# Shared cross-attention: two key tiles weighed in every second step, between the two score products

**Profile.** The page is one execution under the profiler, slowest core; times in us unless marked ns, Lnnn a source line. Parts: engine busy times, 40 slices in busy tenths (PEclk is TensorE's granted clock), DMA queues, the critical chain, the costliest instruction groups (busy, mean ns, idle before and its releaser), DMA issues. The chain is left out here.

```text
span 2275.0 us, 40898 instructions
## 1 busy us (share of the span) xinstructions
PE 2119.2 (93%) x16434; PEld 1471.2 (65%) x16434; DVE 1308.7 (58%) x2298; ACT 998.3 (44%) x1870; POOL 333.2 (15%) x376
## 2 busy tenths in 40 slices
PE   7999999999999988999998899969999999796895
PEld 4777777777777764555554688835555545545795
DVE  4566566666666645555553334457777763766554
ACT  2555555555555553433342011126666663525121
POOL 3322232223223200000000000050000001000331
PEclk9999999999999999999999869979999999898898
DMA  8777777877787631000001212141111101114212
GB/s 246 172 169 183 181 186 168 184 180 165 178 183 195 136 78 35 12 6 6 6 1 43 95 62 88 57 115 25 25 37 31 32 13 41 40 19 178 106 47 79
DMA packets 103119, 216.24 MB, mean 95 GB/s; under 512 B 58626, under 2 KB 67979, under 8 KB 97556
## 3 DMA queue, kind: packets, MB, share of 16 engines
q1 hardware_dynamic: 99620, 204.78, 36.2%
q0 software_dynamic: 2208, 6.03, 0.9%
q10 hardware_dynamic: 1104, 2.82, 0.5%
HBM read 91.15 MB, written 15.20 MB: 47 GB/s over the span
## 5 line engine op out<-in xcount | busy, mean ns | idle before, releaser
L1189 DVE TENSOR_REDUCE L_xattn_maxima<-L_xattn_scores 128x1 f32<-128x800 f32 (+1 forms) x256 | 253.8, 991 | 202.3 <-PE L_xattn_scores L1100 201.6
L1267 ACT ACTIVATE L_xattn_probs_t<-L_xattn_turned 128x640 f32<-128x640 f32 (+1 forms) x256 | 220.9, 863 | 228.5 <-PE L_xattn_turned L1112 228.5
L2154 DVE TENSOR_REDUCE shared_half_maxima<-shared_ring 128x1 f32<-128x578 f32 (+1 forms) x251 | 244.3, 990 | 89.9 <-PE shared_ring L2060 86.9
L1279 ACT ACTIVATE L_xattn_probs<-L_xattn_scores,L_xattn_maxima 128x800 f32<-128x800 f32 (+1 forms) x256 | 235.7, 926 | 119.7 <-DVE L_xattn_maxima L1192 119.7
L2234 ACT ACTIVATE shared_exps<-shared_scores 128x512 f32<-128x512 f32 (+1 forms) x416 | 225.7, 594 | 123.5 <-PE shared_scores L2081 122.9
L1112 PEld LDWEIGHTS L_xattn_turned<-ident,L_xattn_probs 128*128 128x128 f32 x1664 | 188.7, 141 | 80.2 <-issue 62.6
L1112 PE MATMUL L_xattn_turned<-ident,L_xattn_probs 128*128 128x128 f32 x1664 | 228.3, 275 | 10.2 <-ACT L_xattn_probs_t L1267 8.5
L1100 PE MATMUL L_xattn_scores<-L_xattn_k_stack,L_xattn_q_stack 128*128 128x400 f32 (+1 forms) x512 | 156.8, 387 | 9.4 <-DMA L_xattn_k_stack<-L_xattn_k_part 4.9
L2081 PE MATMUL shared_scores<-shared_q,shared_k 128*128 128x512 f32 (+1 forms) x416 | 154.6, 449 | 0.1
L2060 PE MATMUL shared_ring<-shared_k,shared_q 128*128 128x512 f32 x502 | 135.3, 368 | 11.0 <-DMA shared_q<-q_scratch 6.5
L698 POOL CAST cross_k_part<-L_xattn_k_part 128x400 fp32r<-128x400 f32 (+1 forms) x128 | 66.4, 519 | 464.7 <-DVE L_xattn_k_part L772 464.7
(11 more groups left out here) (410 smaller groups left out, 3499.6 us busy)
## 6 DMA issues: line engine op xcount, KB each, us to landing
L_xattn_k_stack<-cross_k_part SPq DMA_DIRECT2D x252, 200.2 KB, 4.2
L_xattn_k_stack<-L_xattn_k_part SPq DMA_DIRECT2D x252, 200.2 KB, 4.3
L_xattn_ctx<-in_ctx_t SPq DMA_DIRECT2D x8, 1602.0 KB, 8.1
ffn_task<-in_ffn_task SPq DMA_DIRECT2D x12, 1024.0 KB, 5.1
cross_ctx<-in_ctx_t SPq DMA_DIRECT2D x7, 1602.0 KB, 7.9
experts_w_in<-in_expert_in SPq DMA_DIRECT2D x8, 1024.0 KB, 11.9
shared_k<-k_scratch SPq DMA_DIRECT2D x64, 100.1 KB, 3.3
k_scratch<-L_xattn_shared_part SPq DMA_DIRECT2D x128, 32.0 KB, 1.7
```

Of the source, the lines that this page charges most:

```text
L1189: nc.vector.reduce_max(maxima[n % 2][:, half:half + 1], cols, axis=AX).then_inc(halves_maxed, 1)
L1267: nc.scalar.activation(probs_t[:, t:t + m, p * P:(p + 1) * P], turned_tiles[:, 0:m, :], ACT.Copy).then_inc(turned_moved, 1)
L1279: nc.scalar.activation(probs[n % 2][:, lo:hi], half_scores[half], ACT.Exp, bias=maxima[n % 2][:, 2:3], scale=SCALE, accum_out=sums[n // GR ...
L2154: nc.vector.reduce_max(half_maxima[:, n, half:half + 1], found[:, 0:HALF_STARTS[half + 1] - HALF_STARTS[half]], axis=AX).then_inc(ring_max ...
```

**Timings so far.**

| what | value |
|---|---|
| median of three runs | 2282.15 us (2277.67 to 2284.04) |
| the profiled execution, its own time | 2276.89 us |
| span of the profiled execution | 2275.0 us |
| mean granted clock of TensorE | 0.957 of full speed |
| TensorE busy over the span (matmuls) | 2119.2 us (93%) |
| VectorE, ScalarE busy over the span | 1308.7 us (58%), 998.3 us (44%) |
| 1600 to 1800 us, inside this stage: TensorE busy | 200.0 us of 200, granted clock 1.00 |
| the same: VectorE, ScalarE busy | 150.5 us, 128.5 us |
| shared scores, 416 matmuls (L2081) | 154.6 us busy, mean 449 ns |
| shared ring, 502 matmuls (L2060) | 135.3 us busy, mean 368 ns |
| shared weighing, 1664 matmuls (L2095) | 133.3 us busy, mean 392 ns |
| exponents, 416 (L2234) | 225.7 us busy, mean 594 ns |
| maxima of the ring, 251 (L2154) | 244.3 us busy, mean 990 ns |

**Computes.**

```python
def _L1_xattn_ref(q, k, v, Wq, bq, Wk, bk, Wv, bv, Wo, bo):
    N_HEADS = 16
    B, S, D = q.shape
    H = N_HEADS
    dk = D // H
    scale = dk ** (-0.5)
    qh = (q @ Wq.T + bq).reshape(B, S, H, dk).transpose(0, 2, 1, 3)
    kh = k @ Wk.T + bk
    vh = v @ Wv.T + bv
    scores = jnp.einsum('bhqd,bkd->bhqk', qh, kh) * scale
    weights = jax.nn.softmax(scores, axis=-1)
    ctx = jnp.einsum('bhqk,bkd->bhqd', weights, vh)
    ctx = ctx.transpose(0, 2, 1, 3).reshape(B, S, D)
    return ctx @ Wo.T + bo
```

**Patch.** Two tiles are weighed in every second step (the odd ones, counted through all batches), the tiles of three and two steps back, and between the step's two score products. In the other steps ring units stand before and behind the second score product. The exponents have five buffers instead of two. The 16 ring units of a batch are spread anew: two in each step without weighing, and one in three or four of the others. Their key columns are cut at 0, 400, 800, 1200, 1602 rather than at multiples of 512, so that both units of a pair have about 800 columns, side by side around the border of the two banks. The maxima are turned in step 8 instead of 7, and the two turns of the finished batch in steps 4 and 6 instead of 2 and 4.

```diff
--- before.py
+++ after.py
@@ -1901,12 +1901,27 @@
     COLUMN_TILES = 4
     TILE_COLS = HEADS * SEQ // COLUMN_TILES
     BUFFERS = SHARED_BUFFERS
-    HALF_STARTS = (0, A_COLS, EVEN_KEYS)
-
-    RING_STEPS = {-6: 1, -5: 1, -4: 1, -3: 2, -2: 1, -1: 1, 0: 1, 1: 2, 2: 1, 3: 1, 4: 1, 5: 2, 6: 1}
-    assert sum(RING_STEPS.values()) == RING_UNITS
-    units_before = {t: sum(n for s, n in RING_STEPS.items() if s < t) for t in RING_STEPS}
-    MAXIMA_STEP, FIRST_TURN_STEP, SECOND_TURN_STEP = 7, 2, 4
+    EXP_BUFFERS = 5
+
+    LEAD = 6
+
+    def weighing_step(n):
+
+        return n % 2 == 1
+
+    def ring_counts(b):
+
+        start = KEY_TILES * (b - 1)
+        extra = (-3, 3) if start % 2 == 0 else (-4, -2, 2, 4)
+        counts = {s: int(s in extra) if weighing_step(start + s) else 2 for s in range(-LEAD, LEAD + 1)}
+        assert sum(counts.values()) == RING_UNITS
+        return counts
+
+    def units_before(b, step):
+
+        return sum(n for s, n in ring_counts(b).items() if s < step)
+
+    MAXIMA_STEP, FIRST_TURN_STEP, SECOND_TURN_STEP = 8, 4, 6
 
     with ExitStack() as stack:
         def sb(name, shape, dtype=F32):
@@ -1915,7 +1930,7 @@
         def sem(name):
             return core.sem(stack, f"shared_{name}")
 
-        exps = [sb(f"exps{i}", [P, HEADS * SEQ]) for i in range(2)]
+        exps = [sb(f"exps{i}", [P, HEADS * SEQ]) for i in range(EXP_BUFFERS)]
         half_maxima = sb("half_maxima", [P, PAIRS, 2])
         maxima = sb("maxima", [P, PAIRS])
         max_rows = sb("max_rows", [PAIRS, P], F32R)
@@ -1933,6 +1948,11 @@
 
             places = (ring[:, 0:2, :], ring[:, 2:4, :], scores[:])
             return places[(i + 1) % 3 if b == 0 else i % 2]
+
+        def ring_columns(b, i):
+
+            low, middle, high = SCORE_CUTS[2 * (i % 2):2 * (i % 2) + 3]
+            return ring_banks(b, i).rearrange("p b n -> p (b n)")[:, BANK - (middle - low):BANK + high - middle]
 
         queries_ready = sem("queries_ready")
         high_ready = sem("high_ready")
@@ -1964,11 +1984,11 @@
 
             found = []
             for ahead, step in ((1, t), (2, t - KEY_TILES)):
-                if step in RING_STEPS and b + ahead < BATCH:
-                    found += [(b + ahead, units_before[step] + i) for i in range(RING_STEPS[step])]
+                if -LEAD <= step <= LEAD and b + ahead < BATCH:
+                    found += [(b + ahead, units_before(b + ahead, step) + i) for i in range(ring_counts(b + ahead)[step])]
             return found
 
-        early_units = [(1, i) for i in range(units_before[0])]
+        early_units = [(1, i) for i in range(units_before(1, 0))]
 
         with core.block() as block:
             @block.sync
@@ -2054,12 +2074,12 @@
                         pe.wait_ge(ring_maxed, u - 2)
                     if b > 0:
                         pe.wait_ge(ring_maxed, u - 1)
-                    banks = ring_banks(b, i)
-                    for s in K_STARTS[2 * half:2 * half + 2]:
-                        w = min(BANK, EVEN_KEYS - s)
-                        last = nc.tensor.matmul(banks[:, s // BANK - 2 * half, 0:w],
+                    columns = ring_columns(b, i)
+                    first = SCORE_CUTS[2 * half]
+                    for s, e in (SCORE_CUTS[2 * half:2 * half + 2], SCORE_CUTS[2 * half + 1:2 * half + 3]):
+                        last = nc.tensor.matmul(columns[:, s - first:e - first],
                                                 q[slot][:, 2 * n:2 * n + 2, :].rearrange("r h q -> r (h q)"),
-                                                k[slot][:, s:s + w], start=True, stop=True)
+                                                k[slot][:, s:e], start=True, stop=True)
                     last.then_inc(ring_filled, 1)
 
                 def turn_maxima(b):
@@ -2069,18 +2089,17 @@
                         pe.wait_ge(heads_ready, b - 1)
                     nc.tensor.transpose(weighed[b % 2][0:PAIRS, 0, 0:P], maxima[:], core.ident[:]).then_inc(maxima_turned, 1)
 
-                def score(b, t):
+                def score(b, t, h):
                     slot = b % BUFFERS
                     m = P if t < KEY_TILES - 1 else LAST_KEYS
-                    for h in range(2):
-                        n = 2 * (KEY_TILES * b + t) + h
-                        if t == 0 and h == 0:
-                            pe.wait_ge(max_row_set[slot], 16 * PAIRS * (b // BUFFERS + 1))
-                        if n >= 2:
-                            pe.wait_ge(exps_done, n - 1)
-                        nc.tensor.matmul(scores[0:m, h, :], k[slot][:, t * P:t * P + m],
-                                         q[slot][:, h * 8:(h + 1) * 8, :].rearrange("r h q -> r (h q)"),
-                                         start=True, stop=True).then_inc(scored, 1)
+                    n = 2 * (KEY_TILES * b + t) + h
+                    if t == 0 and h == 0:
+                        pe.wait_ge(max_row_set[slot], 16 * PAIRS * (b // BUFFERS + 1))
+                    if n >= 2:
+                        pe.wait_ge(exps_done, n - 1)
+                    nc.tensor.matmul(scores[0:m, h, :], k[slot][:, t * P:t * P + m],
+                                     q[slot][:, h * 8:(h + 1) * 8, :].rearrange("r h q -> r (h q)"),
+                                     start=True, stop=True).then_inc(scored, 1)
 
                 def weigh(b, t):
                     m = P if t < KEY_TILES - 1 else LAST_KEYS
@@ -2093,7 +2112,7 @@
                         pe.wait_ge(maxima_moved, b + 1)
                     for c in range(COLUMN_TILES):
                         last = nc.tensor.matmul(weighed[b % 2][32 * c:32 * (c + 1), 0, 0:TILE_COLS], v[0:m, b, t, :],
-                                                exps[n % 2][0:m, c * TILE_COLS:(c + 1) * TILE_COLS],
+                                                exps[n % EXP_BUFFERS][0:m, c * TILE_COLS:(c + 1) * TILE_COLS],
                                                 start=t == 0, stop=t == KEY_TILES - 1, skip_group_check=True)
                     last.then_inc(tile_weighed, 1)
 
@@ -2111,13 +2130,22 @@
 
                 def batch(b):
                     for t in range(KEY_TILES):
-                        score(b, t)
-                        for unit in ring_steps(b, t):
-                            fill_ring(*unit)
-                        if t > 0:
-                            weigh(b, t - 1)
-                        elif b > 0:
-                            weigh(b - 1, KEY_TILES - 1)
+                        step = KEY_TILES * b + t
+                        units = ring_steps(b, t)
+                        score(b, t, 0)
+                        if weighing_step(step):
+                            for n in (step - 3, step - 2):
+                                if n >= 0:
+                                    weigh(*divmod(n, KEY_TILES))
+                            score(b, t, 1)
+                            for unit in units:
+                                fill_ring(*unit)
+                        else:
+                            for unit in units[:1]:
+                                fill_ring(*unit)
+                            score(b, t, 1)
+                            for unit in units[1:]:
+                                fill_ring(*unit)
                         if t == FIRST_TURN_STEP and b > 0:
                             first_turn(b - 1)
                         if t == SECOND_TURN_STEP and b > 0:
@@ -2139,7 +2167,9 @@
                     fill_ring(*unit)
                 for b in range(BATCH):
                     batch(b)
-                weigh(BATCH - 1, KEY_TILES - 1)
+                assert KEY_TILES * BATCH % 2 == 0
+                for t in (KEY_TILES - 2, KEY_TILES - 1):
+                    weigh(BATCH - 1, t)
                 first_turn(BATCH - 1)
                 second_turn(BATCH - 1)
 
@@ -2150,9 +2180,7 @@
                     dve.wait_ge(ring_filled, RING_UNITS * b + i + 1)
                     if i == 0 and b > 0:
                         dve.wait_ge(maxima_ready, b)
-                    found = ring_banks(b, i).rearrange("p b n -> p (b n)")
-                    nc.vector.reduce_max(half_maxima[:, n, half:half + 1], found[:, 0:HALF_STARTS[half + 1] - HALF_STARTS[half]],
-                                         axis=AX).then_inc(ring_maxed, 1)
+                    nc.vector.reduce_max(half_maxima[:, n, half:half + 1], ring_columns(b, i), axis=AX).then_inc(ring_maxed, 1)
 
                 def combine_maxima(b):
                     dve.wait_ge(ring_maxed, RING_UNITS * (b + 1))
@@ -2187,7 +2215,7 @@
 
                 def batch(b):
                     for t in range(KEY_TILES):
-                        if t == 1 and b > 0:
+                        if t == FIRST_TURN_STEP - 1 and b > 0:
                             move_heads(b - 1)
                         if t == FIRST_TURN_STEP + 1 and b > 0:
                             divide(b - 1)
@@ -2227,11 +2255,11 @@
                     for t in range(KEY_TILES):
```

(6 more changed lines are left out.)

**Forecast.** The prediction took TensorE to set the pace in shared attention. Saving 2.7 us less 1.8 us given back leaves 0.9 us a batch, about 14 us in 16 batches: 2267 us, range 2240 to 2288 us.

**Outcome.** Run time stayed within half a per cent, up by 0.32%.

The changed kernel takes 2289.24 us (median; 2281.51 to 2295.32 us), the kernel before, run beside it, 2282.84 us. The ratio is 1.0032 with a 95% interval of 1.0023 to 1.0042: slower by 0.3%, 6.4 us. The profiled execution after took 2290.55 us, its span is 2288.7 us and its mean granted clock 0.956.

The account below looks back on a forecast made before the run.

Parts of the forecast that it names:

- "At most 6.5 x 0.41 = 2.7 us a batch": Shared attention on TensorE: weighing every second step makes 6.5 fewer changes each way per batch, saving at most 2.7 us.
- "0.8 us a batch" for VectorE's ring: Loss of 0.8 us a batch: VectorE busy about 17 us, two ring places, units arriving in bursts of two and three.
- "0.5 us" for ScalarE's exponents: Loss of 0.5 us: the second exponent (0.59 us) starts behind two weighings, and the next step's second score product waits.
- "0.5 us" for the later row of maxima: Loss of 0.5 us: maxima turned one step later need 6.8 us to land, with about 6.3 us left.
- 2.7 - 1.8 = 0.9 us gained: Net gain per batch in shared attention: saving of 2.7 us less 1.8 us given back, about 14 us in 16 batches.
- The strongest way to the other side: Every batch waits 3.5 us, not 1.3, for VectorE's ring and maxima transfers: loses 1.3 us a batch, 2303 us; slower 0.13.

**Why the prediction was wrong.**

The prediction was 2267 us (2240 to 2288), faster with a chance of 0.70; measured were 2289.24 us, slower by 6.4 us.

**The main cause.** Weighing two tiles at once saves TensorE time, but in the new order it waits for two engines that it had hardly waited for, and it waits longer than it saves. Two steps, from one weighing to the next, have two or three ring units (a unit is half of the products that VectorE reduces to the maxima of one pair of heads; the ring has places for two units). Where they have three, TensorE waits for VectorE: the third unit needs the place of the first, which comes free 1.84 us after the first one's filling began, and the two steps take 3.74 us. Where they have two, it waits for ScalarE: the score product behind the two weighings, with its exponent, holds its bank for 1.19 us, TensorE has too little to do until then, and the two steps take 3.22 us. Two kernels that leave work out show the size. With VectorE reducing 400 of about 800 columns of each unit and ScalarE taking the exponent of 128 of 512 columns of each bank, a batch of the changed kernel fell from 22.75 to 20.80 us, by 1.95 us (the shorter reductions alone brought 0.93, the shorter exponents alone 1.07). The same shortening took only 0.15 us off a batch of the kernel before, 22.31 to 22.16 us. So the change brought at least 1.95 - 0.15 = 1.80 us of waiting a batch, and with both engines' work short its order saves 22.16 - 20.80 = 1.36 us. The difference is the 0.44 us by which a batch became longer; the kernel became 6.4 us slower. With one tile weighed in every step and all else of the change kept, the kernel took 2284.5 us, like the kernel before (2284.41 us).

**"At most 6.5 x 0.41 = 2.7 us a batch" are saved by halving the changes to and from the weighing.** The direction held, but the forecast took this upper bound in full, and that is the step that failed: 1.36 us a batch arrived. With the two engines' work made short, two steps with two units took 3.20 us in the old order and 2.89 us in the new one, 0.31 us less and not 0.41. For 6.5 pairs that is 2.0 us a batch, an estimate. The rest fits the waits that the changed kernel still had in that run: from 1540 to 1850 us its weight loads waited 8.2 us for the ring and 7.8 us for the row of maxima, in about 14.9 batches at most 0.55 and 0.52 us a batch. What the other 0.1 us of each pair went into is open. The Trainium skill, TensorEngine Tiling (Array Packing), in its section Key Properties, says that changing the tiling mode drains TensorE; this agrees with the 0.41 us that weight loads stood idle behind every weighing, before and after, also where the exponents took 0.28 us instead of 0.6.

**"0.8 us a batch" for VectorE's ring.** The size was about right: with the reductions alone shortened a batch became 0.93 us shorter.

**"0.5 us" for ScalarE's exponents.** This term was too small by half: with the exponents alone shortened a batch became 1.07 us shorter. The prediction named the right product, but took the delay for a small one. The sum that it should have made is that of the loop through one bank: score product to exponent 0.54 us, exponent 0.60, and 0.05 to the next product, 1.19 us, against the one ring unit and two score products that TensorE streams in the meantime (800 and 2 x 512 columns, 0.76 us at 2.4 GHz, an estimate). The last batch, which has no ring units, shows this wait alone. Before, from its timeline (two steps, 1879.18 to 1881.91, 2.73 us):

```profile
1879.18 0.16 PEld L2095 LDWEIGHTS shared_weighed<-shared_exps,shared_v 128*32 128x32 f32 x8 [0.24 <-issue]
...
1880.67 0.16 PEld L2095 LDWEIGHTS shared_weighed<-shared_exps,shared_v 128*32 128x32 f32 x8 [0.25 <-issue]
...
1881.91 0.16 PEld L2095 LDWEIGHTS shared_weighed<-shared_exps,shared_v 128*32 128x32 f32 x8 [0.24 <-issue]
```

After (one pair, 3.11 us):

```profile
1885.31 0.59 PEld L2114 LDWEIGHTS shared_weighed<-shared_exps,shared_v 65*32 65x32 f32 x16 [0.24 <-issue]
...
1886.85 2.33 ACT L2262 ACTIVATE shared_exps<-shared_scores 128x512 f32<-128x512 f32 x4 [0.78 <-PE shared_scores L2100]
1887.50 0.19 PEld L2100 LDWEIGHTS shared_scores<-shared_q,shared_k 128*128 128x128 f32 x1 [0.89 <-ACT shared_exps L2262]
...
1888.42 0.59 PEld L2114 LDWEIGHTS shared_weighed<-shared_exps,shared_v 128*32 128x32 f32 x16 [0.24 <-issue]
```

ScalarE has 4 x 0.6 = 2.4 us of work in each case. Before it is given some of it beside every weighing; after it stands idle for 0.78 us of each pair and then is what TensorE waits for (0.89 us).

**"0.5 us" for the later row of maxima.** This term was too large. In the changed kernel the first score products' weight loads waited 5.4 us for the row from 1540 to 1850 us, 2.1 of them in the first batch; the rest is some 0.2 us a batch. With the maxima turned one step earlier a batch took 22.69 instead of 22.75 us, and the kernel 2290.38 us, nothing less. The wait is not a fixed loss: with both engines' work short and the batches at 20.80 us it was 7.8 us.

**The sum, 2.7 - 1.8 = 0.9 us gained, was 0.44 us lost.** What was given back, 1.8 us, equals the 1.80 us of waiting that the runs show, but by luck: ScalarE's part was taken at half its size and the row's at several times its size. The whole miss, 0.9 + 0.44 = 1.34 us, then lies in the saving, 2.7 against 1.36 us. This split has a soft edge: the waits that the shortened kernel still had, up to 1.07 us a batch, would make both the saving and the waits larger. Counted to its bound, the saving would be 2.4 and the waits 2.9 us, and the waits were then taken too small as well. In either reading the full saving was set against waits that did not go with it. The strongest way to the other side that the prediction named, waits for the ring and for the row's transfers, was half of it: the ring's wait came, the transfers' hardly did, and ScalarE, whose share was the largest, was left out.

**What to carry to other kernels.**

Before two pieces of work are put together, follow every double-buffered resource once around at the new pace: from the write of a bank through its reader back to the next write (here 1.19 us through ScalarE and 1.84 us through VectorE), and compare it with what the filling engine has to do in between at the closest place of the order, not on average. An engine that is busy for 71% of the time, as VectorE after the change, can still be the limit where its work comes in bursts. To size such waits, shorten the suspected engine's work in both kernels, old and new: the difference of the two gains is what the change has brought.

**What the runs showed of the hardware.**

Idle time of a weight load is a poor measure of lost time. Behind every weighing in four column tiles the next full-width weight load stood idle for 0.41 us, and the profile put this down to ScalarE; with exponents of 128 instead of 512 columns it was 0.41 us as before, in both kernels. Two weighings took 1.00 us from their first weight load to the next full-width one, a single weighing 0.56 us. So a second weighing right behind the first takes 1.00 - 0.56 = 0.44 us, hardly more than its 1024 cycles (0.43 us at 2.4 GHz), so the change of mode is paid once for the two.
